# Experts' results normalised per expert and scattered by token number, in a decoder layer on one core

## The diff under test

`xall` gets two more columns, the token's factor (`D`) and its number (`D + 1`), and both travel with the row into `d_disp`; empty rows hold a number out of bounds. For each batch a result for the case that the expert adds nothing but the token itself is normalised in the loop and stored to `out` ("stat3", "dev3", "norm3", "prestore"); the expert's addition to a row is `factor * output + row`, taken straight from PSUM, and its normalised rows are scattered by GpSimd into `out` by the numbers that came with them. `d_eout`, the gather and the final groups of four tiles are gone. The expert's rows have four buffers, and their loads wait for the scatter that uses the buffer before.

```diff
+    DW = D + 2
+        at(f0 + 14, "stat3", b)
+        at(f0 + 14, "dev3", b)
+        at(f0 + 15, "norm3", b)
+        at(f0 + 16, "prestore", b)
...
-        d_disp = nc.dram_tensor("d_disp", (E * CAP, D), f32).ap()
-        d_eout = nc.dram_tensor("d_eout", (E * CAP, D), f32).ap()
+        d_disp = nc.dram_tensor("d_disp", (E * CAP, DW), f32).ap()
...
+        first = pr[:, 4, :]
...
-        fac = sb("fac", [P, NTOK])
-        xall = sb("xall", [P, NTOK, D])
-
-        first = xall[:, NTOK - 2 * S // D:NTOK, :].rearrange("p t d -> p (t d)")
-
+        xall = sb("xall", [P, NTOK, DW])
...
-        ein = later(2, NR, D)
+        NE = 4
+        ein = later(NE, NR, DW)
...
@@ sync queue
+                if name == "prestore":
+                    sp.wait_ge(s_un, b + 1)
+                    sp.dma_start(out[b].rearrange("(t p) d -> p t d", p=P), y2[:]).then_inc(s_pre, 16)
...
             sp.wait_ge(s_sct, 16 * NTOK)
-            for e in range(2):
-                load_rows(e, e)
+            for e in range(NE):
+                load_rows(e)
             for e in range(2, E):
-                sp.wait_ge(s_et, e - 1)
-                load_rows(e % 2, e)
                 sp.wait_ge(s_eow, e - 1)
                 load_weights(e % 2, e)
-            for n in range(0, NTOK, 4):
-                sp.wait_ge(s_res, n // 4 + 1)
-                sp.dma_start(out.rearrange("b (t p) d -> p (b t) d", p=P)[:, n:n + 4, :],
-                             comb[:, n:n + 4, :]).then_inc(s_out, 16)
-            sp.wait_ge(s_out, 16 * NTOK // 4)
+                if e + NE - 2 < E:
+
+                    sp.wait_ge(s_eo, e - 1)
+                    sp.wait_ge(s_es[e % 2], 16 * NR * (e // 2))
+                    load_rows(e + NE - 2)
+            sp.wait_ge(s_pre, 16 * B)
+            for i in range(2):
+                sp.wait_ge(s_es[i], 16 * NR * (E // 2))
...
@@ GpSimd, constants
+            nc.gpsimd.memset(empty[:], 0.0).then_inc(s_const, 1)
+            nc.gpsimd.iota(xall[:, :, D + 1].bitcast(i32), pattern=[[P, NTOK]], base=0,
+                           channel_multiplier=1).then_inc(s_const, 1)
...
+            pool.wait_ge(s_const, 7)
+            nc.gpsimd.memset(empty.bitcast(i32).rearrange("p (a d) -> p a d", d=DW)[:, :, D + 1],
+                             int(OOB)).then_inc(s_const, 1)
...
@@ GpSimd, jobs and expert stage
+                if name == "dev3":
+                    pool.wait_ge(s_mv3, b + 1)
+                    deviation(mv3[:, :, 1], rs3[:], s_rs3, EPS / 4)
...
-            pool.wait_ge(s_pv, STEPS)
-            pool.wait_ge(s_x2, B)
-            nc.gpsimd.tensor_copy(comb[:].rearrange("p t d -> p (t d)"),
-                                  xall[:].rearrange("p t d -> p (t d)")).then_inc(s_cc, 1)
-            pool.wait_ge(s_cc, 1)
+            pool.wait_ge(s_pre, 16 * B)
             for e in range(E):
-                pool.wait_ge(s_eo, 2 * (e + 1))
+                pool.wait_ge(s_mv4, e + 1)
+                deviation(mv4[:, e % 2, :, 1], rs4[:, e % 2], s_rs4)
+                pool.wait_ge(s_res, e + 1)
                 for r in range(NR):
                     n = min(P, CAP - r * P)
-                    pool.dma_start(d_eout[e * CAP + r * P:e * CAP + r * P + n, :], eo[0:n, e % 2, r, :]
-                                   ).then_inc(s_es[e % 2], 16)
+                    nc.gpsimd.indirect_dma_start(
+                        out=out.rearrange("b s d -> (b s) d"), out_offset=bass.IndirectOffsetOnAxis(
+                            ap=ein[0:n, e % NE, r, D + 1:D + 2].bitcast(i32), axis=0),
+                        in_=res[0:n, e % 2, r, :], in_offset=None, bounds_check=B * S - 1,
+                        oob_is_err=False).then_inc(s_es[e % 2], 16)
...
-            def gather(n):
-                for j in range(4 * n, 4 * n + 4):
-                    nc.gpsimd.indirect_dma_start(
-                        out=comb[:, j, :], out_offset=None, in_=d_eout,
-                        in_offset=bass.IndirectOffsetOnAxis(ap=slots[:, j:j + 1], axis=0),
-                        bounds_check=E * CAP - 1, oob_is_err=False).then_inc(s_g[n], 16)
...
@@ VectorE
+            def later_job(name, b):
+                if name == "stat3":
+                    moments(xall[:, b * ST:(b + 1) * ST, 0:D], st3, mv3, s_mv3, range(ST))
+                if name == "norm3":
+                    dve.wait_ge(s_rs3, b + 1)
+                    normalize(xall[:, b * ST:(b + 1) * ST, 0:D], mv3, rs3, y2, range(ST)).then_inc(s_un, 1)
...
+            def added(e):
+
+                dve.wait_ge(s_eow, e + 1)
+                for r in range(NR):
+                    n = min(P, CAP - r * P)
+                    last = nc.vector.scalar_tensor_tensor(
+                        eo[0:n, e % 2, r, :], banks[5 + e % 2][0:n, r * D:(r + 1) * D],
+                        ein[0:n, e % NE, r, D:D + 1], ein[0:n, e % NE, r, 0:D], ALU.mult, ALU.add)
+                last.then_inc(s_eo, 1)
+                dve.wait_ge(s_eo, e + 1)
+                moments(eo[:, e % 2], st4, mv4[:, e % 2], s_mv4, range(NR))
+
+            def result(e):
+
                 wait_past(dve, s_es[e % 2], 16 * NR * (e // 2))
...
+                dve.wait_ge(s_rs4, e + 1)
+                normalize(eo[:, e % 2], mv4[:, e % 2], rs4[:, e % 2], res[:, e % 2], range(NR)).then_inc(s_res, 1)
+
+
+            dve.wait_ge(s_pv, STEPS)
+            then(nc.vector.memset(eo[:, :, NR - 1, :], 0.0))
+            for e in range(E):
+                hidden(e)
+                if e:
+                    result(e - 1)
+                added(e)
+            result(E - 1)
...
@@ TensorE
-                wait_past(pe, s_eo, 2 * (e - 1))
+                wait_past(pe, s_eo, e - 1)
```

More of the change, by code:

```diff
@@ L166, in decoder_layer @@
         wraw = bias_raw[:, 0:8 * D].rearrange("p (w d) -> p w d", w=8)
[L167 to L171, removed]
+        zeros = bias_raw[:, 8 * D:12 * D]
+        empty = bias_raw[:, 12 * D:12 * D + 5 * DW]
+        etab = bias_raw[0:HD, 18 * D:22 * D]
+        etmp = bias_raw[0:HD, 22 * D:26 * D]
+        epart = bias_raw[0:HD, 26 * D:32 * D].bitcast(bf16).rearrange("p (c r) -> p c r", c=NP)
+        epos = etmp[:, 0:2 * D]
         wT = sb("wT", [P, 8, D])
@@ L270, in decoder_layer @@
         eo = later(2, NR, D)
[L271 to L274, removed]
+        res = later(2, NR, D)
+        st4 = later(NR, 6)
+        mv4 = later(2, NR, 2)
+        rs4 = later(2, NR)
+        st3 = sb("st3", [P, ST, 6])
+        mv3 = sb("mv3", [P, ST, 2])
+        rs3 = sb("rs3", [P, ST])
         banks = [ctx.enter_context(nc.psum_tensor(f"bank{i}", [P, 512], f32)) for i in range(8)]
@@ L280, in decoder_layer @@
         b_side = banks[6:8]
-        NCONST = 9
+        NCONST = 12
         s_win = sem("weights_loaded")
@@ L337, in decoder_layer @@
         s_ew = [sem("expert_weights_loaded_0"), sem("expert_weights_loaded_1")]
-        s_ei = [sem("expert_rows_loaded_0"), sem("expert_rows_loaded_1")]
+        s_ei = [sem(f"expert_rows_loaded_{i}") for i in range(NE)]
         s_et = sem("expert_rows_transposed")
@@ L344, in decoder_layer @@
         s_eow = sem("expert_output_written")
[L345 to L350, removed]
+        s_eo = sem("expert_rows_added")
+        s_mv4 = sem("expert_moments_ready")
+        s_rs4 = sem("expert_deviation_ready")
+        s_res = sem("expert_result_ready")
+        s_un = sem("unchanged_result_ready")
+        s_pre = sem("unchanged_results_stored")
+        s_es = [sem(f"expert_results_stored_{i}") for i in range(2)]
         def wait_full(eng, name, b, arg=0):
@@ L460, in load_weights, with load_rows @@
                 sp.dma_start(w2s[:, i], w2[e].rearrange("(t p) d -> p t d", p=P)).then_inc(s_ew[i], 16)
-            def load_rows(i, e):
+            def load_rows(e):
                 for r in range(NR):
                     n = min(P, CAP - r * P)
-                    sp.dma_start(ein[0:n, i, r, :], d_disp[e * CAP + r * P:e * CAP + r * P + n, :]
-                                 ).then_inc(s_ei[i], 16)
+                    sp.dma_start(ein[0:n, e % NE, r, :], d_disp[e * CAP + r * P:e * CAP + r * P + n, :]
+                                 ).then_inc(s_ei[e % NE], 16)
             def job(name, b, arg):
@@ L577, in _ @@
             nc.gpsimd.memset(zeros[:], 0.0).then_inc(s_const, 1)
+            nc.gpsimd.memset(empty[:], 0.0).then_inc(s_const, 1)
+            nc.gpsimd.iota(xall[:, :, D + 1].bitcast(i32), pattern=[[P, NTOK]], base=0,
+                           channel_multiplier=1).then_inc(s_const, 1)
             nc.gpsimd.iota(rank[:], pattern=[[-1, E]], base=E, channel_multiplier=0,
                            allow_small_or_imprecise_dtypes=True).then_inc(s_const, 1)
-            pool.wait_ge(s_const, 5)
+            pool.wait_ge(s_const, 7)
+            nc.gpsimd.memset(empty.bitcast(i32).rearrange("p (a d) -> p a d", d=DW)[:, :, D + 1],
+                             int(OOB)).then_inc(s_const, 1)
```

(51 more changed lines are left out.)

## The computation

```python
t = x.reshape(-1, D)
probs = softmax(t @ Wr)
idx, pmax = argmax(probs), max(probs)
pos = (position of the token among those of its expert)
kept = pos < cap
flat = idx * cap + minimum(pos, cap - 1)
ein = zeros(E * cap, D).at[flat].add(t * kept).reshape(E, cap, D)
h = relu(einsum('ecd,edf->ecf', ein, W1))
eout = einsum('ecf,efd->ecd', h, W2).reshape(E * cap, D)
comb = where(kept, eout[flat], t)
factor = where(kept, pmax, 1)
x = layernorm(x + comb * factor)
```

## Where the time went without the edit

| | us |
|---|---|
| time, median of 3 runs | 1116.69 (1115.96 to 1117.84) |
| profiled execution: its own time | 1114.24 |
| span in the trace | 1112.5 |
| TensorE busy | 942.5 (85% of the span) |
| VectorE busy | 723.4 (65%) |
| ScalarE busy | 691.4 (62%) |
| GpSimd busy | 393.8 (35%) |

### One profiled run, no edit

One profiled execution on the slowest core, in us unless ns is written; L12 is line 12 of the kernel. 1 busy time (PEld: TensorE's weight loads), 2 busy tenths in 40 slices (PEclk: granted clock), 3 DMA queues, 4 the chain that ended last, 5 costly groups with the idle time before them and its releaser, 6 DMA issues.

```text
span 1112.5 us, 23677 instructions
## 1 busy us (share of the span) xinstructions
PE 942.5 (85%) x8540; PEld 534.3 (48%) x8674; DVE 723.4 (65%) x1867; ACT 691.4 (62%) x1371; POOL 393.8 (35%) x553
## 2 busy tenths in 40 slices
PE   3466679999999999999999999999999999983950
PEld 2134336555655565556555655565455434432740
DVE  5022496778777877787778777877778778702214
ACT  1234337777777777777777777777777677681110
POOL 5445433432353235333533353335223110101246
PEclk9579799999999999999999999999999999996985
DMA  6484771665166516651765166516630211100422
GB/s 197 145 270 138 226 241 59 215 190 167 36 207 200 170 36 210 193 172 37 214 191 169 38 203 193 180 36 192 196 129 26 77 42 40 44 2 22 124 77 64
DMA packets 130295, 149.27 MB, mean 134 GB/s; under 512 B 13347, under 2 KB 115311, under 8 KB 127875
## 3 DMA queue, kind: packets, MB, share of 16 engines
q1 hardware_dynamic: 123587, 141.04, 40.6%
q0 software_dynamic: 1792, 3.30, 1.0%
q10 hardware_dynamic: 4800, 3.40, 0.9%
HBM read 92.30 MB, written 54.96 MB: 132 GB/s over the span
## 4 chain that ended last, share of the span: by engine, by line
PE 57%; DVE 22%; issue 5%; ACT 5%; DMA 3%; POOL 3%; SPq 2%; another core or an unknown queue 2%; ACTq 1%; POOLq 0%; DVEq 0%
PE bank L1014 52%; DVE mx L842 14%; PE bank L1070 6%; DVE zp L889 3%; ACT pr L708 2%; DMA d_rel<-qe 2%; POOL ks_raw L667 1%; SPq L454 1%; ACT pT L749 1%; DVE x L830 1%; DMA bias_raw<-d_rel 1%; DVE mx L845 0%; DVE st L822 0%; POOL zp L618 0%
## 5 line engine op out<-in xcount | busy, mean ns | idle before, releaser
L842 DVE TENSOR_REDUCE mx<-bank 128x1 f32<-128x512 f32 x768 | 503.5, 687 | 169.5 <-PE bank L1014 108.0
L708 ACT ACTIVATE pr<-bank 128x512 f32<-128x512 f32 x832 | 479.1, 601 | 184.5 <-PE bank L1014 171.0
L1014 PE MATMUL bank<-qs,ks_raw 128*128 128x256 bf16 x1664 | 314.5, 273 | 18.6 <-issue 10.5
L1014 PE MATMUL bank<-ks_raw,qs 128*128 128x512 bf16 (+1 forms) x890 | 263.5, 331 | 21.8 <-DVE mx L842 16.8
L618 POOL TENSOR_TENSOR zp<-zp,smx 128x512 f32<-128x512 f32 x128 | 132.8, 1038 | 299.1 <-DVE smx L889 299.1
L1014 PE MATMUL bank<-pr,vb 128*9 128x256 f32 x3328 | 221.6, 380 | 0.1
L1014 PEld LDWEIGHTS bank<-qs,ks_raw 128*128 128x128 bf16 x1664 | 157.0, 98 | 106.0 <-ACT pr L708 9.6
L1014 PEld LDWEIGHTS bank<-ks_raw,qs 128*128 128x128 bf16 x1024 | 87.3, 97 | 181.2 <-DVE mx L842 109.5
L889 DVE CUSTOM_DVE_ANT_0 zp<-bank,bias_raw 128x256 f32<-128x256 f32 x256 | 97.6, 419 | 67.6 <-DMA bias_raw<-d_rel 36.1
L1014 PEld LDWEIGHTS bank<-pr,vb 128*9 128x9 f32 x3328 | 69.0, 89 | 89.9 <-issue 43.6
L749 ACT ACTIVATE pT<-bank 128x512 f32<-128x512 f32 x128 | 76.5, 598 | 28.0 <-PE bank L1070 28.0
(11 more groups left out here) (175 smaller groups left out, 876.3 us busy)
## 6 DMA issues: line engine op xcount, KB each, us to landing
d_rel<-qe SPq DMA_DIRECT2D x128, 256.0 KB, 3.5
bias_raw<-d_rel SPq DMA_DIRECT2D x64, 512.0 KB, 4.6
ks_raw<-d_k SPq DMA_DIRECT2D x96, 300.8 KB
d_k<-kp SPq DMA_DIRECT2D x24, 401.0 KB, 5.3
ctxs<-in_ctx_dram SPq DMA_DIRECT2D x8, 768.0 KB, 5.4
sq<-d_sq SPq DMA_DIRECT2D x32, 144.0 KB
sk<-d_sk SPq DMA_DIRECT2D x96, 48.0 KB
qs<-d_q SPq DMA_DIRECT2D x32, 144.0 KB
```

The costliest lines, as they stand in the source:

```text
L708: nc.scalar.activation(pr[:, n % NPR, :], b_sc[n % 3][:, :], ACT.Exp, scale=SCALE).then_inc(s_ex, 1)
L842: nc.vector.tensor_reduce(mx4[:, h, st, c % NFC:c % NFC + 1], bank[:, 0:CH], AX, ALU.max).then_inc(s_mr, 1)
L1014: return nc.tensor.matmul(dst, lhsT, rhs, start=start, stop=stop, skip_group_check=shared)
```

## Expected

It took the experts' output path to bound the kernel's end and TensorE, at 6.06 us an expert, the expert stage. About 27 us removed less 10 coming back is 17 us, so 1099 us, between 1090 and 1107.

## Timing with the edit

Run time stayed within half a per cent, down by 0.4%.

| | us |
|---|---|
| before, median | 1116.69 (1115.96 to 1117.84) |
| after, median of 11 runs | 1111.99 (1110.27 to 1115.80) |
| ratio after / before | 0.996 (0.9949 to 0.9971) |
| span in the trace, before and after | 1112.5 and 1109.2 |

The change makes the kernel 4.7 us faster; 17 were forecast. The stretch that it was to remove did go; most of it came back in the attention loop and in the expert stage. The two traced executions took 1114.24 and 1111.06 us, 3.2 apart and not 4.7; the table divides their spans at points that both traces have: the deviation of the second normalisation (GpSimd, `rs`) in the first and in the last batch, TensorE's first transpose of expert rows, and VectorE's first instruction on the last expert's output.

The account below looks back on a forecast made before the run.

Parts of the forecast that it names:

- What the end of the kernel loses: After the last expert's output: 38.4 us of storing, gathering, adding and normalising shrink to 11 us, removing about 27 us.
- The attention loop: Extra constants at the start and VectorE's work of the earlier batches in the main loop cost about 1.5 us together.
- Late weights: Expert stage: weights queued behind row loads that wait for scatters stall TensorE 3 us at experts 3 and 6, 6 us in all.
- The forecast's other case: Expert stage: late scatters make four sets of weights some 7 us late, giving about 1119 us; chance of slower 0.03.
- VectorE holding TensorE between two evictions: Expert stage: VectorE's longer work between two evictions holds TensorE some 0.2 us an expert, 1.5 us in all.
- The pre-store ahead of the first row loads: Before the expert stage: the last batch's pre-store goes ahead of the first row loads and costs 1.3 us.
- The sum: Whole kernel: 27 us removed less 10 us given back is 17 us, so 1099 us.

## Afterwards

### Why the prediction was wrong

The main cause: about 18 of the 24 us that the end of the kernel lost were given back, half in the attention loop and half in the expert stage. In the loop VectorE waits in order for GpSimd: with the normalisation of the unchanged tokens put two steps later, the loop went from 732.1 to 724.9 us and the kernel to 1105.4. In the expert stage TensorE waits for weights behind row loads that wait for scatters: with a row buffer for every expert the kernel took 1106.6, and with both 1099.2; beside these the kernel before took 1115.5, which puts the changed one at 1111.1.

- **What the end of the kernel loses: right in kind, 3.7 us too much.** The forecast was that storing, gathering, adding and normalising after the last expert, 38.4 us, leave 11. They left 14.7. From the last expert's output to the first scatter were 6.2 us instead of 5.0, because GpSimd was still scattering the expert before: the moments were ready at 1096.44, GpSimd came to them at 1097.70. The three scatters took what was forecast. Behind the start of the last one came 5.8 us instead of about 3.2.
- **The attention loop: the step that failed.** The forecast put the longer start and VectorE's work in the loop at 1.5 us together. The start alone took 1.3 in this trace (2.1 to 3.0 in the traces of the variants); the loop took 9.0. The work was counted, the wait in front of it was not: a normalisation needs the deviation from GpSimd, and in GpSimd's queue it had been put behind two scatters, about 1 us each, of the same batch, themselves late behind a split of keys. VectorE stood 1.20 us in the second batch, 6.1 us in five batches, and TensorE stood with it, as the scores' two banks were not emptied. The work itself, 1.35 us a batch, cost the loop only 1.8 us in all seven batches once the wait was gone; most of it took the place of waits of VectorE for TensorE's scores, which between 300 and 1000 us are 124.8 us with it and 129.2 without. Without the part for unchanged tokens the loop took 723.1 us, as before the change.
- **Late weights: right in kind and number, one place off, and the price too low.** The forecast had TensorE wait about 3 us at experts 3 and 6, for weights queued behind row loads that wait for a scatter. It waited 2.94 and 3.44 us, at experts 3 and 5 (counted from 0). Counted from where VectorE takes expert 0's output, the weights of expert 3 were there after 15.0 us (1043.14 to 1058.12), as the forecast has it. The forecast's other case, four sets of weights some 7 us late, did not come. Left out was what came behind the waits: TensorE's granted clock was 0.64 and 0.67 in the next 4 us, where it is 1.00 in an undisturbed expert. The stage grew by 9.1 us, 6.4 of it the waits; in the 4 us behind each wait TensorE was busy throughout (4.18 of 4.20 us, 3.99 of 4.00), so most of the other 2.7 is the clock. With eight row buffers the waits and the low clock behind them were both gone. That price does not come with every wait: with the normalisation of the unchanged tokens put two steps later, one wait of 2.88 us was followed by a granted clock of 1.00 and one of 2.75 us by 0.64.
- **VectorE holding TensorE between two evictions: did not happen.** 1.5 us were forecast. TensorE's waits for VectorE in the stage are 0.5 us in all, as before the change.
- **The pre-store ahead of the first row loads: right.** 1.3 us forecast, 1.0 measured, from the last batch's deviation to the first transpose.
- **The sum.** Of the nearly 14 us that the forecast missed in the span, the start and the loop make 8.8, the end 3.7 and the expert stage 1.6 (3.1 more behind the weights, 1.5 less from VectorE); the pre-store gave back 0.3. The forecast's own sum is a little off as well: 1116.7 less 17 is 1099.7, not 1099, and four sets of weights 7 us late would come to nearer 1122 than to the 1119 that it gave.

What stays open: of the 5.8 us behind the last scatter's start, about 2.3 are its landing; then the sync queue waits 3.5 us for the end of the program, where it waited 1.3 before. All five traces with scatters at the end show the 3.5, and its cause was not tried. Nor was it tried to make the next expert's deviation on GpSimd ahead of a scatter, which might take away the 1.77 us that it stands in each expert.

### What to carry to other kernels

Here the work put into the loop cost less by its length than by what it waited for: an operation that needs a small result from another engine has to stand as many steps behind its request as that engine's queue is long at this place, and the timeline of the other engine tells how long that is. A load whose buffer depends on the slowest stage should not stand ahead of the loads that the fastest stage needs next in the same queue. When a new stage per expert runs beside TensorE, its engine's full period, waits for a round trip included, is to be held against TensorE's: once TensorE no longer waited for weights, 6.6 against 6.0 us was enough to take over the end.

### What the runs showed of the hardware

In these traces a scatter of up to 128 rows occupied GpSimd 0.92 to 1.11 us and 0.30 us passed to the next one, also where a third scatter has 64 rows (0.92 to 0.93). The Trainium skill, "DMA: Bandwidth & Descriptors", section "SWDGE vs HWDGE vs iDMA", says that for DMAs issued from GpSimd a program on its cores computes the descriptors; the rows agree in that GpSimd is busy for each scatter. Raising two columns to a power took GpSimd 0.73 us, three 0.89 and, before the change, four 1.04: about 0.16 us for each further column, and by these three some 0.4 us (an estimate) that do not depend on the columns.

Between the end of VectorE's last normalisation and the start of the first scatter that waits for it lie 0.8 us (1099.91 to 1100.71), and 0.3 us lie between VectorE's last copy and GpSimd's first plain store before the change (1074.70 to 1075.00).
